# Fused convolution and quantized SwiGLU on eight cores: the first down products placed in the fourth group's scan, other rooms for tiles and a table, weight loads in halves

## The chip, the cores and the metric
The kernel runs on the 8 cores of one Trainium2 chip. Each core does one eighth of the work, with no exchange between cores. The metric is the device time of the slowest core in microseconds. Before the change it is 207.28 us, the median of 3 runs (207.03 to 207.59). A profile is one further execution, and its rows are from the slowest core unless another is named.

## The reference
The input `x` has 32 sequences of 128 channels with 2048 positions. Each channel is convolved along its positions with a long kernel, the sum of 64 damped complex modes, a mask by length is applied, and the result goes through a feed-forward part with dynamic quantization. The output is `x` plus that.

```python
K = 2.0 * einsum('hn,hnl->hl', Ct, exp(P)).real          # per channel, 2048 taps
y = irfft(rfft(u) * rfft(K))[..., :L] + u * D[:, None]   # causal convolution, then masked by length
qg, sg = dynamic_quant(x_flat, inv_gate)                 # row maximum / 127, rounded to integers
gate = quant_gemm(qg, sg, w_gate, s_wgate)               # 2048 -> 1024
up = quant_gemm(qu, su, w_up, s_wup)                     # 2048 -> 1024
inter = clip(silu(gate) * up, -10, 10)
qi, si = dynamic_quant(inter, inv_inter)
out = quant_gemm(qi, si, w_down, s_wdown)                # 1024 -> 2048
return x + out
```

## The kernel before, in words
A core has 16 channels in four groups of four. A group is 4 channels x 32 sequences = 128 rows of 2048 positions, which is one full set of partitions for the feed-forward part. The groups go through a pipeline of two parts.

**Convolution of group g.** Four tiles of x (256 KB, one per channel) are loaded by `load_x` into staging slots (`x_slots`, `SLOT`), and split into a high and a low f16 half by `high_part` on ScalarE and `low_part` on VectorE or GpSimd. A slot is free for the next tile when `low_part` of the one before is done. Tables are made per group: the decay table `d` (`make_d`, GpSimd), its f16 halves `tab_c` (`high_c`, `low_c`), `tab_b` (product `turn_b` on TensorE, halves by `high_b` and `low_b`), and `tab_t`, which `load_t` reads back from a scratch tensor in HBM (512 KB). `states(g)` sums each block into states; six `double(g, n)` then carry the states on from block to block. Each is twelve small products on TensorE, then `high_states` on ScalarE and `low_states` on VectorE, and only then can the next one start. This chain of rounds is the scan. `within` and `from_states` give the convolved rows in PSUM, and `y_rows` copies them.

**Feed-forward part of group m.** `turn_y` transposes; `scaled`, `largest` and `scale` on VectorE find the row maxima for gate and up; `rounded_gate` (ScalarE) and `rounded_up` (GpSimd) round; `turn_q` and `turned_q` transpose back. `gate_up(m, n)` is one half (512 columns, 16 products) of gate (n = 0, 1) or up (n = 2, 3). `gate`, `silu`, `weighted`, `up` and `inner` form the inner rows, `turn_inner` and `turned_inner` transpose them to `qiT`, and `down(m, n)` gives 512 of the 2048 output columns in 8 products. `result` scales and adds the residual, which `residual` loads, and `store` writes.

**Order.** Every engine's list of instructions is written out by hand and runs in order; semaphores are the only link. All small loads and the stores are issued on SP's queue, and an issue that waits for a semaphore holds all later issues. The three weight matrices are read as f32 and cast to bf16 by GpSimd's software queue: `load_w` for gate and up (9 transfers of 4 or 2 of the 16 blocks), `load_wd` for down (5 transfers). The last three of wd are issued only when the room of group 1's tables, which lies in wd, is free: after `conv_done` reaches 8. `down(0, 0)` waits for all five (`wd_in`).

**Before, around the change** (the end of TensorE's list shows it): `gate_up(1, 0)`, `turn_y(2)`, `turn_inner(0)`, `gate_up(1, 1)`, then `down(0, 0)`, `down(0, 1)`, `turn_b(3)`, `down(0, 2)`, `down(0, 3)`, `states(3)` and the scan of group 3, whose doubles stand inside `gate_up(1, 2)` and `gate_up(1, 3)`. Tiles 14 and 15 of x (channels 2 and 3 of group 3) use slots 1 and 0 again. The table of group 3 goes to the room of `tab_t`, which also holds `qiT`, so its load waits for all of `down(0, n)`. Lines in the rows: L1540 double, L1695 down, L1635 gate and up, L1500 turn_b, L1528 states, L1563 and L1566 within, L1576 from_states, L1593 turn_y, L1612 turn_q, L1668 turn_inner, L1719 spread of a parameter row, L510 wd's issue, L542 low_part, L633 low_c, L726 high_b, L753 rounded_gate, L1258 scaled, L1265 largest, L1303 inner, L1340 result.

Of the kernel before, what the change touches and what calls it, by code (L numbers as in the profile page):

```python
# [23 lines left out]
CPG = P // B  # L24
# [33 lines left out]
def program(nc, x_tok, x_conv, lens, params, d_row, w_gate, s_gate, w_up, s_up, w_down, s_down, inv_gate, inv_up,  # L58
            inv_inter, out):
    ctx = ExitStack()  # L60
    with ctx:
# [110 lines left out]
        SLOT = (0, 1, 2, 3, 4, 5, 6, 7, 0, 1, 8, 0, 1, 0, 1, 0)  # L172
# [10 lines left out]
        tab_t_of = [(tab_t1 if g == 1 else tab_t[:, :, :, :]).rearrange("p a b c -> p a (b c)").rearrange(  # L183
# [100 lines left out]
        dn_ps = [SS + MM] + [MM + YY] * (TAIL - 1) + [SS + MM, YY + SS + MM]  # L284
# [57 lines left out]
        x_in = [sem(f"x_in{s}") for s in range(2 * CPG + 1)]  # L342
# [54 lines left out]
        def _(sp):  # L397
            def load_x(g, c):

                n = CPG * g + c  # L400
                if SLOT[n] == 8:

                    sp.wait_ge(spread_done, ROWS)
                if slot_before(n) >= 0:
                    sp.wait_ge(u_lo, slot_before(n) + 1)
                sp.dma_start(x_slots[SLOT[n]], x_conv[n, :, :]).then_inc(x_in[SLOT[n]], 16)  # L406

# [6 lines left out]
            def residual(m, n):  # L414
# [3 lines left out]
                elif n == 0:  # L418

                    sp.wait_ge(spread_done, SPREADS)  # L420
# [47 lines left out]
            residual(0, 0)  # L468
            residual(0, 1)
            for c in range(CPG):  # L470
                load_x(3, c)
            residual(0, 2)
            residual(0, 3)
            store(0, 0)
            store(0, 1)

            sp.wait_ge(dn_done, 4)
            load_t(3)
# [17 lines left out]
        def _(pool):  # L496
# [7 lines left out]
            def load_w(g, k, count=4):  # L504
                w, src, landed = ((wg, w_gate, wg_in), (wu, w_up, wu_in))[g]
                pool.dma_start(w[:, k:k + count, :], src[k:k + count, :, :].rearrange("k p n -> p k n")
                               ).then_inc(landed[k // 4], 16)
# [176 lines left out]
            low_part(3, 3)  # L684
            weighted(1, 0)
            weighted(1, 1)
            rotation(3)
# [14 lines left out]
        def _(act):  # L702
# [161 lines left out]
            high_states(0, 4)  # L864
            high_c_half(1, 0, d1_ready, c1_hi)
            high_states(0, 5)
            high_states(0, 6)
            spread(1)
# [50 lines left out]
            y_rows(2, 3)  # L919
            turned_q(1, 1)  # L920
            rounded_inner(0)
            high_c(3)
            turned_inner(0)
            high_part(3, 2)
            high_part(3, 3)
            silu(1, 0)
            silu(1, 1)
            high_b(3, 0)
            high_b(3, 1)
            rounded_gate(2)  # L930
            for n in range(4):
                high_states(3, n)
            turned_q(2, 0)
            for n in range(4, STATES):
                high_states(3, n)
# [20 lines left out]
        def _(dve):  # L956
# [442 lines left out]
            scaled(2, 0)  # L1399
            dve.wait_ge(qT_done, 8)  # L1400
# [3 lines left out]
            result(0, 0)  # L1404
            result(0, 1)
            low_b(3, 0)
            low_b(3, 1)
            largest(2, 0)
            scale(2, 0)
            largest(2, 1)  # L1410
            scale(2, 1)
            low_states(3, 0)
            result(0, 2)
            low_states(3, 1)
            result(0, 3)
            low_states(3, 2)
            low_states(3, 3)
            up(1, 0)
            inner(1, 0)
            low_states(3, 4)  # L1420
# [7 lines left out]
            scale_inner(1)  # L1428
            dve.wait_ge(qiT_done, 4)
# [38 lines left out]
        def _(pe):  # L1468
# [38 lines left out]
            def states(g):  # L1507
# [8 lines left out]
                if g == 3:  # L1516

                    pe.wait_ge(o_ready, 2)
# [97 lines left out]
            def gate_up(m, n, steps={}):  # L1616
# [13 lines left out]
                for k in range(NB):  # L1630
                    if half == 0 and k % (NB // 2) == 0:
                        pe.wait_ge(qT_sb, 4 * m + 2 * g + k // (NB // 2) + 1)
                    if m == 0 and n == 0 and k % 4 == 0:
                        pe.wait_ge(wg_in[k // 4], 32 if k == 8 else 16)
# [7 lines left out]
            def up_both(m, steps):  # L1642

                pe.wait_ge(y_ready, 2 * CPG)
                for k in range(NB):
                    if k % 4 == 0:
                        pe.wait_ge(wu_in[k // 4], 16)
# [11 lines left out]
            def turn_inner(m):  # L1659
                pe.wait_ge(ti_ready, m + 1)  # L1660

                if m == TAIL:
# [11 lines left out]
            def down(m, n):  # L1674
# [4 lines left out]
                if m == 0 and n >= 2:  # L1679

                    pe.wait_ge(g_scaled, n + 1)
# [7 lines left out]
                for k in range(KIN):  # L1689
                    if n == 0 and k % (KIN // 2) == 0:  # L1690
                        pe.wait_ge(qiT_sb, 2 * m + k // (KIN // 2) + 1)
                    if m == TAIL and n == 3 and k == TURN_AT:
# [3 lines left out]
                                     start=(k == 0), stop=(k == KIN - 1))  # L1696
                last.then_inc(dn_done, 1)
# [47 lines left out]
            double(0, 3)  # L1745
            within(0, 0)
            double(0, 4)
            within(0, 1)
            double(0, 5)
            spread(12, 13)  # L1750
# [40 lines left out]
            turn_inner(0)  # L1791
            gate_up(1, 1)
            down(0, 0)
# [75 lines left out]
```

## Time and profile before
| | |
|---|---|
| median of 3 runs | 207.28 us |
| profiled execution | 208.5 us, span of its slowest core 206.7 us |
| spans of the eight cores | 196.8, 205.6, 206.5, 206.7, 198.7, 204.9, 202.3, 205.4 us |
| busy on core 3 | TensorE 180.2 us, VectorE 140.5, ScalarE 91.7, GpSimd 83.7 |
| DMA on core 3 | 28.11 MB landed: software queue 12.58 MB, hardware queue 15.29 MB |

The span goes from a core's first instruction to its last, and the profiled execution's time is longer by what lies around it. TensorE's busy time counts matmuls from issue to modelled end, so neighbours overlap a little. The software queue's megabytes are counted as they land (bf16); the reads are twice that.

### The profile page before, as it was taken

The page shows a single profiled execution, that of the slowest core. Times are in us where ns is not written, and L with a number is a line of the kernel's source. Part 1 is how long each engine was busy: PE and PEld are TensorE (multiplying, and loading weights), DVE is VectorE, ACT ScalarE, POOL GpSimd, SP SyncE. Part 2 cuts the span into 40 slices and gives each one's busy share as a digit, 9 for nine tenths or more (in the row PEclk, how much of TensorE's full clock was granted, in tenths as well). Part 3 has the DMA queues.
Part 4 walks back from the last instruction along what each step waited for, and adds up shares of the span by engine and source line. Part 5 has one row for each costly group of instructions (what it writes and reads, how often), then busy time and mean ns, then how long its engine had stood idle before and what let it go on. Part 6 is the DMA issues. An engine that isn't in the chain of part 4 may idle for free.

```text
span 206.7 us, 3591 instructions; the slowest of 8 cores (196.8 to 206.7 us)
## 1 busy us (share of the span) xinstructions
PE 180.2 (87%) x1368; PEld 102.8 (50%) x1368; DVE 140.5 (68%) x295; ACT 91.7 (44%) x169; POOL 83.7 (40%) x106
## 2 busy tenths in 40 slices
PE   1999697969969999898896599998999999999980
PEld 0333184447545498355662256466744545544440
DVE  6999996965994322969939059955299956258550
ACT  2499963545676383246572313355601254310200
POOL 7649405203965935940562560300000070040970
PEclk9999999999999999999999669999999999999997
DMA  2999994999999999999999211886004795000565
GB/s 67 188 158 236 187 191 86 163 178 209 153 215 189 171 205 154 173 152 155 174 189 211 98 51 55 148 163 92 6 0 101 121 210 179 0 2 3 120 182 104
DMA packets 14711, 28.11 MB, mean 136 GB/s; under 512 B 1740, under 2 KB 4060, under 8 KB 14438
## 3 DMA queue, kind: packets, MB, share of 16 engines
q0 software_dynamic: 5344, 12.58, 40.4%
q1 hardware_dynamic: 9350, 15.29, 32.5%
q8 instruction: 11, 0.18, 0.3%
q14 instruction: 6, 0.05, 0.1%
HBM read 36.24 MB, written 4.22 MB: 196 GB/s over the span
## 4 chain that ended last, share of the span: by engine, by line
PE 47%; DMA 26%; DVE 10%; SPq 6%; ACT 4%; issue 4%; POOL 0%; POOLq 0%
DMA wd<-w_down 17%; PE y_ps L1635 10%; DMA inv_gu<-x_conv 9%; PE mm_ps L1635 7%; PE s_ps L1695 6%; PE y_ps L1695 3%; PE mm_ps L1695 3%; DVE amax L1265 3%; PE y_ps L1576 3%; PE y_ps L1563 3%; SPq L448 2%; PE tp_ps L1612 2%; PE s_ps L1635 2%; PE s_ps L1540 2%; SPq L406 2%
## 5 line engine op out<-in xcount | busy, mean ns | idle before, releaser
L648 POOL TENSOR_SCALAR xs<-xs,rs 128x2048 f32<-128x2048 f32 x4 | 7.9, 1970 | 50.6 <-DVE rs L1274 50.6
L1258 DVE TENSOR_TENSOR xs<-tp_ps,inv_gu 128x1024 f32<-128x1024 bf16 x16 | 18.6, 1218 | 9.3 <-PE tp_ps L1593 9.3
L1635 PE MATMUL y_ps<-wu,qT 128*128 128x512 bf16 x96 | 22.0, 379 | 0.0
L1635 PE MATMUL mm_ps<-wg,qT 128*128 128x512 bf16 x96 | 21.4, 379 | 0.0
L1265 DVE TENSOR_REDUCE amax<-xs 128x1 f32<-128x2048 f32 x8 | 18.2, 2276 | 0.0
L1695 PE MATMUL s_ps<-wd,tab_t 128*128 128x512 bf16 (+1 forms) x48 | 13.0, 435 | 4.4 <-DMA wd<-w_down 4.4
L770 ACT ACTIVATE qT<-tp_ps 128x1024 bf16<-128x1024 int16 x14 | 13.7, 1020 | 6.3 <-PE tp_ps L1612 6.1
L736 ACT ACTIVATE xst<-s_ps,sign 128x128 f16<-128x128 f32 x21 | 7.7, 365 | 18.2 <-PE s_ps L1540 16.5
L1136 DVE SCALAR_TENSOR_TENSOR xst<-s_ps,sign,xst 128x128 f16<-128x128 f32 x21 | 7.3, 347 | 11.8 <-ACT xst L736 11.8
L643 POOL TENSOR_TENSOR q_gate<-q_gate,sw_u 128x512 f32<-128x512 f32 x8 | 10.0, 1272 | 11.9 <-ACT q_gate L777 11.9
L1635 PEld LDWEIGHTS mm_ps<-wg,qT 128*128 128x128 bf16 x96 | 9.3, 98 | 10.6
L1635 PEld LDWEIGHTS y_ps<-wu,qT 128*128 128x128 bf16 x96 | 8.9, 97 | 9.5
L747 ACT ACTIVATE y<-y_ps 128x512 bf16<-128x512 f32 x16 | 9.3, 599 | 8.4 <-PE y_ps L1576 8.4
L753 ACT ACTIVATE xs<-xs,rs 128x2048 f32<-128x2048 f32 x3 | 6.0, 2002 | 14.8 <-DVE rs L1274 14.8
L1540 PEld LDWEIGHTS s_ps<-xst,lam 128*128 128x128 f16 x216 | 7.0, 96 | 10.3 <-issue 9.8
L1695 PE MATMUL mm_ps<-wd,tab_t 128*128 128x512 bf16 (+1 forms) x56 | 12.0, 364 | 0.0
L1540 PE MATMUL s_ps<-xst,lam 128*128 128x32 f16 x216 | 8.1, 176 | 3.8 <-DVE xst L1136 3.6
L1695 PEld LDWEIGHTS s_ps<-wd,tab_t 128*128 128x128 bf16 x48 | 5.4, 114 | 11.9 <-DMA wd<-w_down 4.9
L1713 PE MATMUL tp_ps<-wd,pick 10*128 10x512 f32 x8 | 7.4, 1072 | 4.3 <-DMA wd<-s_down 4.3
L1563 PE MATMUL y_ps<-u,tab_t 128*128 128x512 f16 x36 | 9.7, 378 | 0.9 <-ACT y L747 0.9
L1576 PE MATMUL y_ps<-xst,tab_c 128*128 128x224 f16 x72 | 8.6, 259 | 1.9 <-issue 1.9
L708 ACT ACTIVATE u<-x_stage 128x512 f16<-128x512 f32 x9 | 5.4, 624 | 10.4 <-DMA x_stage<-x_conv 10.4
(245 smaller groups left out, 399.2 us busy)
## 6 DMA issues: line engine op xcount, KB each, us to landing
wu<-w_up POOLq DMA_DIRECT2D x4, 1024.0 KB, 42.0
wg<-w_gate POOLq DMA_DIRECT2D x3, 1024.0 KB, 18.4
wd<-w_down POOLq DMA_DIRECT2D x3, 1024.0 KB, 26.1
x_stage<-x_conv SPq DMA_DIRECT2D x9, 256.0 KB, 9.7
inv_gu<-x_tok SPq DMA_DIRECT2D x2, 1024.0 KB, 10.5
out<-inv_gu SPq DMA_DIRECT2D x7, 256.0 KB, 4.1
tab_t<-kpad SPq DMA_DIRECT2D x3, 512.0 KB, 6.3
qT<-x_conv SPq DMA_DIRECT2D x4, 256.0 KB, 9.7
```

The source lines that it names most:

```text
L643: pool.tensor_tensor(out=gate, in0=gate, in1=sw_u[:, part], op=ALU.mult).then_inc(weighed, 1)
L648: pool.tensor_scalar(xs[:, 1, :], xs[:, 1, :], rs[:, 1:2], ROUND, ALU.mult, ALU.add).then_inc(t_ready[1], 1)
L736: act.activation(xst_of[g][:, 0, :, B * a:B * b], s_of[g][:, :, B * a:B * b], ACT.Copy, scale=sign[:, 0:1]).then_inc(x_hi[g % 2], 1)
L747: act.activation(y[:, :, c, :], y_ps[:, c % 2, :].rearrange("p (i b) -> p i b", b=B), ACT.Copy, scale=1.0 / KSCALE).then_inc(y_ready, 1)
L770: act.activation(qT[:, n // 2, 8 * (n % 2):8 * (n % 2) + 8, :].rearrange("p k t -> p (k t)"), qT_ps[i][n].bitcast(I16), ACT.Copy).then_inc ...
L1258: last = dve.tensor_tensor(out=xs[:, g, part], in0=tp_ps[:, half, :], in1=inv_gu[:, g, part], op=ALU.mult)
L1265: dve.tensor_reduce(amax[:, g:g + 1], xs[:, g, :], axis=AX.X, op=ALU.max, apply_absolute_value=True).then_inc(amax_ready, 1)
L1540: last = pe.matmul(s_of[g][:, c, B * n + B:B * n + 2 * B], lam_of[g][:, w, c, :, :].rearrange("p f n -> p (f n)"), xst_of[g][:, v, c, B * ...
L1563: pe.matmul(y_ps[:, s, :], tab_t_g[:, c, 0:P, w], u[:, c, v, :], start=(w == 0 and v == 0), stop=False, skip_group_check=True)
L1576: last = pe.matmul(blocks(y_ps[:, s, :], 2 + odd, STATES), tab_c[:, c, w, P * odd:P * odd + P], xst[:, v, c, :].rearrange("p (k b) -> p k ...
L1635: last = pe.matmul(gu_ps[m][n], qT[:, g, k, :], w[:, k, 512 * half:512 * half + 512], start=(k == 0), stop=(k == NB - 1))
L1695: last = pe.matmul(dn_ps[m][n][:, 0:width], qiT_of[m % 2][:, k, :], wd[:, k, first:first + width], start=(k == 0), stop=(k == KIN - 1))
```

## The change
The four `down(0, n)` are taken from their place ahead of group 3's states and put behind `gate_up(1, 2)` and behind `turn_q(2, 1)`; the doubles of group 3 are spread over `gate_up(1, 2)`, `down(0, 0)`, `down(0, 1)` and `gate_up(1, 3)`. All four use the PSUM room MM. The lists of the other engines follow. Tiles 14 and 15 of x get slots in `xo`; group 3's table goes to the room of `d_last`; the x tiles of group 3 are issued after `states(2)`, and group 0's residual after that table. `load_w` issues two blocks at a time, 16 transfers of 512 KB. One spread of a parameter row and two doubles of group 0 change places.

```diff
@@ -169,7 +169,8 @@
         x_slots += [inv_gu[:, 1, QUARTER * n:QUARTER * n + QUARTER] for n in (2, 3)]
         rows_room = early(2 * 512, F32)
         x_slots += [rows_room]
-        SLOT = (0, 1, 2, 3, 4, 5, 6, 7, 0, 1, 8, 0, 1, 0, 1, 0)
+        x_slots += [xo[:, n, :] for n in range(2)]
+        SLOT = (0, 1, 2, 3, 4, 5, 6, 7, 0, 1, 8, 0, 1, 0, 9, 10)
...
-        tab_t_of = [(tab_t1 if g == 1 else tab_t[:, :, :, :]).rearrange("p a b c -> p a (b c)").rearrange(
+        tab_t_of = [(tab_t1 if g % 2 else tab_t[:, :, :, :]).rearrange("p a b c -> p a (b c)").rearrange(
...
-        dn_ps = [SS + MM] + [MM + YY] * (TAIL - 1) + [SS + MM, YY + SS + MM]
+        dn_ps = [MM + MM] + [MM + YY] * (TAIL - 1) + [SS + MM, YY + SS + MM]
...
-        x_in = [sem(f"x_in{s}") for s in range(2 * CPG + 1)]
+        x_in = [sem(f"x_in{s}") for s in range(2 * CPG + 3)]
@@ -401,6 +402,9 @@
                 if SLOT[n] == 8:
 
                     sp.wait_ge(spread_done, ROWS)
+                if SLOT[n] > 8:
+
+                    sp.wait_ge(spread_done, SPREADS)
                 if slot_before(n) >= 0:
                     sp.wait_ge(u_lo, slot_before(n) + 1)
                 sp.dma_start(x_slots[SLOT[n]], x_conv[n, :, :]).then_inc(x_in[SLOT[n]], 16)
@@ -415,9 +419,9 @@
 
                 if m > 0:
                     sp.wait_ge(o_out[n], 16 * m)
-                elif n == 0:
-
-                    sp.wait_ge(spread_done, SPREADS)
+                elif n < 2:
+
+                    sp.wait_ge(u_lo, 3 * CPG + 3 + n)
                 elif n == 2:
 
                     sp.wait_ge(d_ready, GROUPS - 2)
@@ -465,17 +469,15 @@
             sp.wait_ge(conv_done, CPG)
             load_t(2)
             load_x(2, CPG - 1)
-            residual(0, 0)
-            residual(0, 1)
+            sp.wait_ge(s_done, 3 * CPG)
             for c in range(CPG):
                 load_x(3, c)
-            residual(0, 2)
-            residual(0, 3)
+            sp.wait_ge(d_ready, GROUPS - 2)
+            load_t(3)
+            for n in range(4):
+                residual(0, n)
             store(0, 0)
             store(0, 1)
-
-            sp.wait_ge(dn_done, 4)
-            load_t(3)
             store(0, 2)
             store(0, 3)
...
@@ -503,8 +505,9 @@
 
             def load_w(g, k, count=4):
                 w, src, landed = ((wg, w_gate, wg_in), (wu, w_up, wu_in))[g]
-                pool.dma_start(w[:, k:k + count, :], src[k:k + count, :, :].rearrange("k p n -> p k n")
-                               ).then_inc(landed[k // 4], 16)
+                for at in range(k, k + count, 2):
+                    pool.dma_start(w[:, at:at + 2, :], src[at:at + 2, :, :].rearrange("k p n -> p k n")
+                                   ).then_inc(landed[k // 4], 16)
...
@@ -682,9 +685,9 @@
             pool.wait_ge(u_lo, 3 * CPG + 2)
             low_part(3, 2)
             low_part(3, 3)
+            rotation(3)
             weighted(1, 0)
             weighted(1, 1)
-            rotation(3)
             rounded_up(2)
...
             high_states(0, 4)
+            spread(1)
             high_c_half(1, 0, d1_ready, c1_hi)
             high_states(0, 5)
             high_states(0, 6)
-            spread(1)
             high_c_half(1, 1, d1_ready, c1_hi)
...
             high_part(3, 1)
             y_rows(2, 2)
             y_rows(2, 3)
+            high_c(3)
             turned_q(1, 1)
             rounded_inner(0)
-            high_c(3)
-            turned_inner(0)
             high_part(3, 2)
             high_part(3, 3)
+            turned_inner(0)
+            high_b(3, 0)
+            high_b(3, 1)
             silu(1, 0)
             silu(1, 1)
-            high_b(3, 0)
-            high_b(3, 1)
+            high_states(3, 0)
+            high_states(3, 1)
             rounded_gate(2)
-            for n in range(4):
-                high_states(3, n)
-            turned_q(2, 0)
-            for n in range(4, STATES):
-                high_states(3, n)
+            high_states(3, 2)
+            high_states(3, 3)
+            turned_q(2, 0, 0, 1)
+            high_states(3, 4)
+            turned_q(2, 0, 1, 2)
+            high_states(3, 5)
+            high_states(3, 6)
             turned_q(2, 1)
...
             low_part(3, 1)
             dve.wait_ge(qT_done, 6)
             scaled(2, 0)
+            low_b(3, 0)
+            low_b(3, 1)
             dve.wait_ge(qT_done, 8)
             scaled(2, 1)
             gate(1, 0)
             gate(1, 1)
-            result(0, 0)
-            result(0, 1)
-            low_b(3, 0)
-            low_b(3, 1)
+            low_states(3, 0)
             largest(2, 0)
             scale(2, 0)
+            low_states(3, 1)
             largest(2, 1)
             scale(2, 1)
-            low_states(3, 0)
-            result(0, 2)
-            low_states(3, 1)
-            result(0, 3)
             low_states(3, 2)
+            result(0, 0)
             low_states(3, 3)
             up(1, 0)
+            low_states(3, 4)
+            result(0, 1)
             inner(1, 0)
-            low_states(3, 4)
             low_states(3, 5)
             up(1, 1)
             low_states(3, 6)
...
             scale_inner(1)
+            result(0, 2)
+            result(0, 3)
             dve.wait_ge(qiT_done, 4)
             scaled(3, 0)
...
                 if g == 3:
 
-                    pe.wait_ge(o_ready, 2)
+                    pe.wait_ge(qiT_sb, 2)
...
-                        pe.wait_ge(wg_in[k // 4], 32 if k == 8 else 16)
+                        pe.wait_ge(wg_in[k // 4], 32)
...
-                        pe.wait_ge(wu_in[k // 4], 16)
+                        pe.wait_ge(wu_in[k // 4], 32)
...
@@ -1659,6 +1666,8 @@
             def turn_inner(m):
                 pe.wait_ge(ti_ready, m + 1)
 
+                if m == 1:
+                    pe.wait_ge(o_ready, 4)
                 if m == TAIL:
...
-            def down(m, n):
+            def down(m, n, steps={}):
                 if n == 0:
                     if m == 0:
                         pe.wait_ge(wd_in, 16 * 5)
 
-                if m == 0 and n >= 2:
-
-                    pe.wait_ge(g_scaled, n + 1)
+                if m == 0 and n < 2:
+
+                    pe.wait_ge(g_scaled, n + 3)
+                elif m == 0:
+
+                    pe.wait_ge(o_ready, n - 1)
...
                     last = pe.matmul(dn_ps[m][n][:, 0:width], qiT_of[m % 2][:, k, :], wd[:, k, first:first + width],
                                      start=(k == 0), stop=(k == KIN - 1))
+                    if k in steps:
+
+                        double(*steps[k])
                 last.then_inc(dn_done, 1)
...
             spread(11, 12)
             double(0, 3)
+            spread(12, 13)
+            double(0, 4)
             within(0, 0)
-            double(0, 4)
+            double(0, 5)
             within(0, 1)
-            double(0, 5)
-            spread(12, 13)
             from_states(0, 0)
             from_states(0, 1)
...
@@ -1789,19 +1804,18 @@
             gate_up(1, 0)
             turn_y(2)
             turn_inner(0)
+            turn_b(3)
             gate_up(1, 1)
-            down(0, 0)
-            down(0, 1)
-            turn_b(3)
+            states(3)
+            gate_up(1, 2, {5: (3, 0)})
+            down(0, 0, {0: (3, 1)})
+            down(0, 1, {2: (3, 2)})
+            turn_q(2, 0)
+            gate_up(1, 3, {0: (3, 3), 7: (3, 4), 14: (3, 5)})
+            turn_q(2, 1)
             down(0, 2)
             down(0, 3)
-            states(3)
-            gate_up(1, 2, {3: (3, 0), 9: (3, 1), 15: (3, 2)})
-            turn_q(2, 0)
-            gate_up(1, 3, {2: (3, 3), 10: (3, 4)})
-            turn_q(2, 1)
             within(3, 0)
-            double(3, 5)
             within(3, 1)
             from_states(3, 0)
```

## Rows read from the trace of the kernel before

**Rows 1.** The page's first line.
```profile
span 206.7 us, 3591 instructions; the slowest of 8 cores (196.8 to 206.7 us)
```

**Rows 2.** The chain of waits, core 3: start us, us, what.
```profile
81.09 35.04 DMA wd<-w_down
```

**Rows 3.** Timeline of TensorE, core 3: start, us, line, out<-in, count [idle before].
```profile
41.68 1.10 PE L1719 MATMUL tp_ps<-xo,xs 128*128 128x512 f32 x2
...
102.46 1.05 PE L1612 MATMUL tp_ps<-ident,xs 128*128 128x128 bf16 x16 [1.00 <-issue]
...
116.17 6.57 PE L1695 MATMUL s_ps<-wd,tab_t 128*128 128x512 bf16 x16 [4.41 <-DMA wd<-w_down]
...
123.92 3.62 PE L1695 MATMUL mm_ps<-wd,tab_t 128*128 128x512 bf16 x16
...
131.01 0.45 PE L1540 MATMUL s_ps<-xst,lam 128*128 128x32 f16 x12 [0.30 <-DVE xst L1136]
...
144.74 0.81 PE L1563 MATMUL y_ps<-u,tab_t 128*128 128x512 f16 x3 [0.69 <-ACT y L747]
...
149.59 3.62 PE L1695 MATMUL mm_ps<-wd,tab_t 128*128 128x512 bf16 x16
```

**Rows 4.** Busy time by windows: us, engines' busy us, granted clock, DMA share, GB/s.
```profile
116.17:122.74 6.57, 6.57 (x19) 2.49 (x20) 1.45 (x2) 1.46 (x3) 5.59 (x5) 0.54 0.11 40
```

**Rows 5.** Timeline of TensorE on core 2, `turn_q(1, 1)` and `down(0, 0)`.
```profile
103.20 1.05 PE L1612 MATMUL tp_ps<-ident,xs 128*128 128x128 bf16 x16 [1.00 <-issue]
...
117.46 5.06 PE L1695 MATMUL s_ps<-wd,tab_t 128*128 128x512 bf16 x16 [4.95 <-DMA wd<-w_down]
```

**Rows 6.** DMA queues from 57 to 72 us: packets, MB, share of 16 engines.
```profile
q0 software_dynamic: 842, 1.67, 73.5%
q1 hardware_dynamic: 838, 1.19, 33.1%
```

**Rows 7.** DMA queues from 81.5 to 90 us.
```profile
q0 software_dynamic: 554, 1.37, 105.5%
```

**Rows 8.** Timeline of GpSimd, core 3.
```profile
49.80 3.82 POOL L612 TENSOR_TENSOR wd<-z_room 128x1024 f32<-128x1024 f32 x2 [12.15 <-DVE wd L1150]
...
69.61 1.34 POOL L510 DMA_DIRECT2D wd<-w_down  x2
...
79.62 2.04 POOL L510 DMA_DIRECT2D wd<-w_down  x3 [5.50 <-PE y_ps L1576]
...
107.10 2.14 POOL L633 TENSOR_TENSOR tab_c<-tab_b,tab_c 128x1024 f16<-128x1024 f32 x1 [1.86 <-ACT tab_c L721]
112.94 1.15 POOL L542 TENSOR_TENSOR u<-x_stage,u 128x512 f16<-128x512 f32 x1 [3.70 <-ACT u L708]
```

**Rows 9.** wd's first four issues, each in its window: KB, us to landing.
```profile
wd<-w_down POOLq DMA_DIRECT2D x1, 1024.0 KB, 26.1
...
wd<-w_down POOLq DMA_DIRECT2D x1, 512.0 KB, 28.3
...
wd<-w_down POOLq DMA_DIRECT2D x1, 1024.0 KB, 25.2
...
wd<-w_down POOLq DMA_DIRECT2D x1, 1024.0 KB, 31.6
```

**Rows 10.** Timeline of ScalarE, core 3.
```profile
123.45 1.27 ACT L726 ACTIVATE tab_b<-y_ps 128x512 f16<-128x512 f32 x2 [5.83 <-PE y_ps L1500]
128.08 2.00 ACT L753 ACTIVATE xs<-xs,rs 128x2048 f32<-128x2048 f32 x1 [3.35 <-DVE rs L1274]
```

**Rows 11.** Timeline of VectorE, core 3.
```profile
107.52 4.62 DVE L1258 TENSOR_TENSOR xs<-tp_ps,inv_gu 128x1024 f32<-128x1024 bf16 x4 [3.18 <-PE tp_ps L1593]
...
125.38 2.27 DVE L1265 TENSOR_REDUCE amax<-xs 128x1 f32<-128x2048 f32 x1
...
130.78 0.75 DVE L1340 SCALAR_TENSOR_TENSOR mm_ps<-mm_ps,sc_i,sw_d 128x512 f32<-128x512 f32 x1
...
136.28 0.46 DVE L1303 TENSOR_SCALAR q_gate<-q_gate 128x512 bf16<-128x512 bf16 x1
```

## The prediction
> **What bounds the kernel now.** I read the page's first line, the chain of waits, TensorE's instructions in order of time, the clock by windows, and the DMA queues. The profiled execution took 208.5 us, its slowest core spans 206.7 [rows 1]; the median of the runs shown is 207.28, so a gain in the span is taken off 207.28.
> The chain shows one long transfer: the last piece of wd, issued at 81.1, 35.0 us under way [rows 2]. TensorE runs into it at 116.17: `down(0, 0)` starts after 4.41 us of idleness, and the 16 products of `down(0, 0)` and `down(0, 1)` need 6.57 us, where the next 16 need 3.62 [rows 3]. The granted clock of that stretch was 0.54, about the lower of TensorE's two levels (1.2 of 2.4 GHz), after the wait [rows 4]. From 149.59 on, `down(1, 0)` to the end, TensorE has no wait in the timeline; the rest, 57.1 us (206.7 - 149.6), moves as a block with whatever happens before it. So what counts is the stretch from `turn_q(1, 1)` at 102.46 to 149.59: 47.1 us [rows 3].
> Core 2 is the other late one: its `turn_q(1, 1)` starts at 103.20, 0.74 later than core 3's, and its wd lands at 117.46 [rows 5].
>
> **The change part by part.**
> *TensorE's work in the stretch.* The change reorders it; no product is added or removed. A timeline row ends about 0.16 us after the next can start (102.46 with 1.05 us would end at 103.51; sixteen products of 512 columns take 3.62 in the row, 3.46 from start to start), so each printed wait is 0.16 longer from start to start. Waits there: 4.57 before wd, 0.46 at `double(3, 0)`, 0.85 before `within(3, 2)`, and 2.95 lost to the clock (6.57 - 3.62) [rows 3]. 47.1 less these 8.8 is 38.3 us of work, a 0.4 us wait ahead of `turn_y(3)` left inside.
> *When wd is wanted.* 0.216 us for 512 columns gives 0.89 for `turn_q`, 3.46 for half of gate or up, 1.3 for `turn_b(3)` (24 x 128 columns), 2.3 for `states(3)` (24 x 224); a double takes 0.30 [rows 3]. From 102.46: `gate_up(1, 0)` 103.35, `turn_y(2)` 106.8, `turn_inner(0)` 107.7, `turn_b(3)` 108.15, `gate_up(1, 1)` 109.45, `states(3)` 112.9, `gate_up(1, 2)` 115.2 with one double inside, `down(0, 0)` 119.0. On core 2 it is 119.8. wd landed at 116.2 and 117.5, so the wait goes, with 2.3 to 2.8 us to spare, if wd's landing stays.
> *Does it stay?* From 57 to 72 the software queue moved 1.67 MB beside 1.19 MB of the hardware queue [rows 6]; alone (81.5 to 90) 1.37 MB [rows 7]. That is 0.111 against 0.161 MB per us: 1 MB of hardware traffic costs the weights 0.63 MB, or 3.9 us. Before, nine 256 KB tiles (2.36 MB) went beside them from 57 us on. After, five x tiles and the 0.52 MB table, 1.83 MB, and the four residual quarters only from about 108.5. Without these wd lands at 116.1 - 0.53 x 3.9 = 114.1; with them between 116 (half of them by then) and 118.2 (all). I take 116.6, and core 2's 1.3 later, 117.9 against 119.8: hidden.
> *Sixteen transfers.* Seven more issues on POOL at 0.67 each (1.34 for two). Five fall before POOL's 12.15 us of idleness ahead of 49.80 [rows 8]; the two early ones lie before waits on VectorE; uncovered they would cost 1.3. In the queue: pieces of wd issued at 69.6, 70.3, 79.6 and 80.3 [rows 8] landed 26.1, 28.3, 25.2 and 31.6 later [rows 9], that is 95.7, 98.6, 104.8 and 111.9: 2.9 us for the half-size one, 6.2 for the whole one after it. Two halves cost no more than a whole: 0 per extra transfer. Upper bound: the last, a half too, landed at 116.1 [rows 2], 4.2 us after a whole that took 7.1, or 1.3 for each extra one. I take 0, since the first pair had the queue nearly to itself.
> *Table and low table ahead of `states(3)`.* `low_c(3)` on POOL began at 107.10 after 1.86 us on ScalarE's `high_c(3)` [rows 8]; `high_c(3)` now precedes `turned_q(1, 1)`, which waits for TensorE anyway, so `low_c(3)` runs 105.25 to 107.4, ahead of `turn_b(3)` at 108.15. The x tiles of channels 14 and 15 held `low_part` until 112.94 and later [rows 8], because they waited for staging slots; in the rooms of xo all four are issued at about 81.5 and should land at 91 to 101 (four tiles of 0.262 MB at 0.079 MB per us, the first 10 us after its issue, an estimate from the hardware queue's rate) [rows 6]. `low_part(3, 3)` then ends at 109.7. `high_b` and `low_b` take 1.27 and about the same [rows 10]; VectorE first finishes half of `scaled(2)` (4.62 for four, from 107.52) [rows 11], so tab_b stands at 111.1, 1.8 us ahead of `states(3)`.
> *The six doubles.* Each round is double, ScalarE, VectorE, double. New waits, worked out along the queues from the rows' durations: `double(3, 2)`, wanted at 121.6, has `largest(2, 1)` (2.27 us) [rows 11] in VectorE's queue until 121.6 and `rounded_gate(2)` (2.00) [rows 10] in ScalarE's until 120.8 ahead of its round: 0.4. `double(3, 5)`, wanted at 128.2, has `result(0, 1)` and `inner(1, 0)`, four instructions of 0.46 to 0.75 us [rows 11], ahead: 0.6. `within(3, 2)` waits 0.3 for y, where 0.85 stood. Sum 1.3. Ends: 0, or 0.85 at each of six doubles (the longest of the stretch) [rows 3], 5.1.
> *Other waits.* `down(0, 2)` and `down(0, 3)` wait for `result(0, 0)` and `result(0, 1)`, about 123.4 and 127.3, wanted at 130.3 and 132.0; `turn_inner(1)` for `result(0, 3)`, 136.7, wanted at 140.2. All of TensorE is queued behind them, so only a slip of 3 us or more on VectorE would count. On SP the residual now waits for `low_part(3, 2)`, ahead of the stores; the first result wants it at 122.7, it is issued near 108.5. The clock loss goes with the wait. `spread(12, 13)` moves between two doubles where TensorE waited for VectorE; worth 0, at most its own 1.10 [rows 3].
> *Sum.* 38.3 + 1.3 = 39.6. Core 3 reaches `down(1, 0)` at 142.1 instead of 149.6 (-7.5, span 199.2); core 2 at 142.8, span 199.9. The slowest core goes from 206.7 to 199.9, -6.8: 207.28 - 6.8 = 200.5 us, about 201.7 for a profiled execution.
>
> **The rivals.**
> *A tight scan.* The wait for wd goes, and doubles wait instead, 0.5 us each and `double(3, 5)` a microsecond. For it: two of the gaps are seven products, 1.5 us, against a round that cost TensorE 0.46 even with VectorE just freed. Against: the other gaps are over 2 us. About 203.
> *wd still late.* The x tiles and the table now all fall into wd's own stretch, and landing slips to 121 on core 2: 1.2 us of wait, some lower clock; 202.5 to 203. For it: 1.57 MB in a burst. Against: the weights get 57 to 81 nearly for themselves. With a landing at 123 and the whole clock loss, nothing is gained.
> *Slower: the queue pays for each transfer.* Every extra transfer costs the upper bound, 1.3 us: 9.1 us, wd at 125.7, TensorE waits 6.7 at `down(0, 0)` and loses 2.95 to the clock again: 207.28 - 6.8 + 9.65 = 210.1. It decides from 0.9 us for each (landing at 122.9). The first half transfer speaks against it [rows 9], the last for it [rows 2].
> The Trainium skill's page "DMA: Bandwidth & Descriptors", counts about 2 us fixed for each transfer (section "Anatomy of one DMA — SWDGE (gpsimd) path") and advises 1 MiB or more in each (section "Rules for kernel authors"). As a cost in the queue that would be 14 us for seven, and a time near 215 (an estimate from that page). The trace does not agree while the queue is full, 2.9 us against 6.2.
>
> **How the numbers follow.** Forecast 0.74 (198.8 to 202), tight scan 0.11, wd late 0.08, the slower rival 0.05, and 0.02 that it comes out even. 0.3% (0.6 us) is about what can be told from no change here. Faster: 0.92; same 0.02; slower 0.06, the last including early delays that I do not see. The range reaches from no new wait and core 2 a little nearer to core 3 (198.0) to a tight scan near its upper end (204.0).
>
> **What would show it.** Right: no idle time at `down(0, 0)`, its products at 3.5 us for 16, clock near 1.00 from 103 to the end, `states(3)` starting near 113 with no wait, `down(1, 0)` near 142 to 143, wd landing at 114 to 118, waits of at most 0.6 at `double(3, 2)` and `double(3, 5)`. Wrong: wd landing after 120, `states(3)` held by a late x tile or tab_b, more than 3 us of waits in the six doubles, or a late start of `turn_q(1, 1)`.

## The result, and the profile after the change

The changed kernel takes 201.14 us (median; 199.22 to 202.77) beside 207.44 for the kernel before: ratio 0.967, 95% interval 0.959 to 0.974. A second measurement gave 200.59 us, ratio 0.969 (0.964 to 0.974). Predicted were 200.5 us, between 198.0 and 204.0. The profiled execution took 201.56 us. Some executions fall into a slower state of the chip, 202.77 here: the ratios are of the others alone, and the profiles of the rooms alone and of e10_first below show slower ones.

From the page of the kernel after: span, TensorE's line, the granted clock and the DMA share in 40 slices, the chain of waits, and the weights' issues.
```profile
span 200.0 us, 3585 instructions; the slowest of 8 cores (194.3 to 200.0 us)
...
PE 178.1 (89%) x1353; PEld 103.1 (52%) x1368; DVE 139.7 (70%) x295; ACT 92.0 (46%) x169; POOL 88.5 (44%) x113
...
PEclk9999999997999999999999999999999999999997
DMA  3979993999999999999999930112603690000244
...
PE 51%; DMA 15%; DVE 13%; SPq 7%; ACT 4%; issue 4%; POOL 4%; POOLq 0%
...
wu<-w_up POOLq DMA_DIRECT2D x8, 512.0 KB, 36.0
wd<-w_down POOLq DMA_DIRECT2D x3, 1024.0 KB, 21.6
```
The span is 6.7 us below that of [rows 1]. The long transfer of wd [rows 2] has left the chain, and the clock has no dip where `down(0, 0)` runs; ahead of the last slice, where TensorE is done, it dips once, in the tenth (45 to 50 us), of which more below.

The timeline of TensorE after, on core 6, the slowest (start, us, line, operation, count; idle time before it in brackets); it answers to [rows 3, 5].
```profile
104.92 1.05 PE L1619 MATMUL tp_ps<-ident,xs 128*128 128x128 bf16 x16 [1.00 <-issue]
...
115.40 2.46 PE L1535 MATMUL s_ps<-u,tab_b 128*128 128x224 f16 x24
...
121.45 0.38 PE L1707 MATMUL mm_ps<-wd,tab_t 128*128 128x512 bf16 x1
121.67 0.46 PE L1547 MATMUL s_ps<-xst,lam 128*128 128x32 f16 x12
121.97 2.32 PE L1707 MATMUL mm_ps<-wd,tab_t 128*128 128x512 bf16 x10
124.45 0.45 PE L1547 MATMUL s_ps<-xst,lam 128*128 128x32 f16 x12 [0.17 <-DVE xst L1143]
124.75 1.24 PE L1707 MATMUL mm_ps<-wd,tab_t 128*128 128x512 bf16 x5
...
131.07 0.45 PE L1547 MATMUL s_ps<-xst,lam 128*128 128x32 f16 x12 [0.34 <-DVE xst L1143]
...
139.39 0.81 PE L1570 MATMUL y_ps<-u,d_last 128*128 128x512 f16 x3 [0.20 <-ACT y L750]
...
144.46 3.40 PE L1707 MATMUL mm_ps<-wd,tab_t 128*128 128x512 bf16 x15
```
`states(3)` and `down(0, 0)` start with nothing in brackets. Between two doubles, ten down products (seven of `down(0, 0)`, three of `down(0, 1)`) take 2.32 us, which is 0.232 each in the row and 0.216 from start to start. The last line is `down(1, 0)`; where its first record is missing, as here, it is put 0.90 us behind the start of `turn_y(3)` below (143.34 here, so 144.24), as on the cores whose records are whole.

Windows of the same core (us; busy time of TensorE, its weight loads, VectorE, ScalarE, GpSimd; granted clock; DMA share; GB/s); they answer to [rows 4].
```profile
115.00:121.00 6.00, 5.94 (x52) 4.13 (x52) 4.78 (x6) 2.00 (x4) 2.50 (x2) 1.00 0.25 90
121.00:130.00 9.00, 8.78 (x95) 5.01 (x95) 7.64 (x16) 5.23 (x7) 1.97 (x1) 1.00 0.09 31
```
The clock is 1.00 where it was 0.54.

With two marks, the starts of `turn_q(1, 1)` and of `down(1, 0)`, each core's span falls into a start, a stretch and a tail. From the profiles, eight cores each:

| kernel | `turn_q(1, 1)` starts, us (mean) | to `down(1, 0)`, us | to the end, us |
|---|---|---|---|
| before | 99.8 to 103.5 (102.0) | 41.5 to 47.3 | 55.4 to 57.1 |
| after | 99.2 to 104.9 (100.9) | 39.3 | 55.7 to 55.9 |
| after, again | 99.1 to 102.5 (100.8) | 39.3 | 55.7 to 55.9 |
| whole transfers | 100.8 to 105.8 (102.7) | 39.3 | 55.7 to 56.4 |
| first two gate transfers halved | 98.9 to 106.8 (101.6) | 39.3 | 55.7 to 56.9 |
| later transfers halved | 99.7 to 102.7 (101.7) | 39.3 | 55.7 to 57.3 |
| halves alone | 98.7 to 101.9 (100.5) | 40.5 to 46.0 | 55.5 to 56.4 |
| unread products | 99.2 to 103.5 (101.7) | 43.3 to 44.3 | 55.5 to 56.0 |
| rooms alone | 100.2 to 106.5 (103.3) | 40.0 to 46.4 | 55.7 to 56.5 |
| old staging slots | 98.7 to 102.0 (100.4) | 41.1 to 44.6 | 55.7 to 56.9 |
| late wd | 98.9 to 102.8 (100.8) | 42.5 to 45.2 | 55.7 to 56.7 |
| later wd | 98.9 to 103.2 (101.0) | 50.2 to 52.0 | 55.7 to 55.9 |

The stretch is what the change was about, and after it all eight cores agree within 0.02 us (39.32 to 39.34). The start now makes the difference between cores: the slowest core is the one that is late at `turn_q(1, 1)`.

### The profile page after: what moved, and what is told of

It is laid out like the page before. It is cut to its first block, busy times and chain, and to the rows that moved or that the text cites. A ratio compares the mean times of both kernels' runs of the same rounds, so it can differ in the third digit from the quotient of the medians.

```text
span 200.0 us, 3585 instructions; the slowest of 8 cores (194.3 to 200.0 us)
## 1 busy us (share of the span) xinstructions
PE 178.1 (89%) x1353; PEld 103.1 (52%) x1368; DVE 139.7 (70%) x295; ACT 92.0 (46%) x169; POOL 88.5 (44%) x113
## 4 chain that ended last, share of the span: by engine, by line
PE 51%; DMA 15%; DVE 13%; SPq 7%; ACT 4%; issue 4%; POOL 4%; POOLq 0%
PE mm_ps L1642 10%; DMA inv_gu<-x_conv 8%; PE y_ps L1642 7%; DMA x_stage<-x_conv 7%; PE mm_ps L1707 6%; PE y_ps L1570 4%; PE y_ps L1707 3%; DVE amax L1272 3%; PE s_ps L1707 3%; PE y_ps L1583 3%; PE tp_ps L1619 3%; SPq L452 3%; PE s_ps L1535 2%; DVE xs L1265 2%; PE s_ps L1547 2%
## 5 line engine op out<-in xcount | busy, mean ns | idle before, releaser
L1642 PE MATMUL y_ps<-wu,qT 128*128 128x512 bf16 x92 | 21.0, 379 | 0.1
L1642 PE MATMUL mm_ps<-wg,qT 128*128 128x512 bf16 x92 | 20.8, 379 | 0.2
L1707 PE MATMUL mm_ps<-wd,tab_t 128*128 128x512 bf16 (+1 forms) x71 | 15.8, 367 | 0.1
L739 ACT ACTIVATE xst<-s_ps,sign 128x128 f16<-128x128 f32 x21 | 7.6, 364 | 14.9 <-PE s_ps L1547 13.0
L1583 PE MATMUL y_ps<-xst,tab_c 128*128 128x224 f16 x72 | 9.1, 270 | 2.5 <-issue 2.5
L509 POOL DMA_DIRECT2D wg<-w_gate x8 | 6.1, 762 | 11.2 <-DMA kpad<-q_gate 10.6
L1707 PEld LDWEIGHTS mm_ps<-wd,tab_t 128*128 128x128 bf16 x72 | 6.8, 98 | 6.5
L780 ACT ACTIVATE q_gate<-q_gate 128x512 f32<-128x512 f32 x8 | 5.0, 630 | 10.4 <-DVE q_gate L1289 10.3
L1583 PEld LDWEIGHTS y_ps<-xst,tab_c 128*128 128x128 f16 x72 | 7.1, 102 | 3.4 <-issue 2.7
## 6 DMA issues: line engine op xcount, KB each, us to landing
tab_t<-kpad SPq DMA_DIRECT2D x2, 512.0 KB, 10.8
```

The costliest lines, as they stand in the source:

```text
L739: act.activation(xst_of[g][:, 0, :, B * a:B * b], s_of[g][:, :, B * a:B * b], ACT.Copy, scale=sign[:, 0:1]).then_inc(x_hi[g % 2], 1)
L1583: last = pe.matmul(blocks(y_ps[:, s, :], 2 + odd, STATES), tab_c[:, c, w, P * odd:P * odd + P], xst[:, v, c, :].rearrange("p (k b) -> p k ...
L1642: last = pe.matmul(gu_ps[m][n], qT[:, g, k, :], w[:, k, 512 * half:512 * half + 512], start=(k == 0), stop=(k == NB - 1))
L1707: last = pe.matmul(dn_ps[m][n][:, 0:width], qiT_of[m % 2][:, k, :], wd[:, k, first:first + width], start=(k == 0), stop=(k == KIN - 1))
```

## The experiments

**The changed kernel again (a_again)**, beside the kernels with whole transfers and with `turn_q(1, 1)` inside.

> The changed kernel as it is, as the base of this group. Theory (the wait for wd is gone and about 39.3 us stand between turn_q(1, 1) and down(1, 0) on every core): about 200 to 201.5 us, ratio to before near 0.967. What is left over between runs should lie ahead of turn_q(1, 1), not behind it.

200.59 us (199.1 to 202.09), ratio 0.969 (0.964 to 0.974). The stretch is the same as in the first profile; the slowest start is 102.5 us, not 104.9.

**Unread products ahead of `down(0, 0)` (e3_busy).** The kernel before, with 17 products that nothing reads in the place of the wait.
```diff
             gate_up(1, 1)
+            keep_busy(17)
             down(0, 0)
```


> The kernel before with 17 products put before down(0, 0) that nobody reads (3.7 us of work), so that TensorE does not stand idle while wd is on its way. Theory (of the loss at down(0, 0), 4.4 us is the wait and about 3 us the lower clock after it): down(0, 0) starts when it did, but its products take 3.6 us for 16 instead of 6.6, granted clock 1.00, and the kernel gains 2 to 3 us: 204.3 to 205.5. Rival (the slow products have another cause, such as the weights' landing or reads of a room still being written): they stay at 6 us, no change.

205.22 us, ratio 0.991 (0.987 to 0.995). Timeline of TensorE and a window, core 2:
```profile
112.59 3.83 PE L1707 MATMUL y_ps<-qT,ident 128*128 128x512 bf16 x17
116.26 3.62 PE L1695 MATMUL s_ps<-wd,tab_t 128*128 128x512 bf16 x16
```
```profile
116.20:119.70 3.50, 3.50 (x18) 1.57 (x16) 1.45 (x2) 1.23 (x3) 3.23 (x3) 1.00 0.04 13
```
The first sixteen down products need 3.62 us and not 6.57 [rows 3], at clock 1.00 and not 0.54 [rows 4]: the slow products of before came from the wait. Reads of a wd still landing do not explain them: on core 4 here TensorE was idle for 0.90 us behind the unread products until wd landed, and the sixteen that began right then took 3.63 us. The sum closes: 47.1 on core 3 before, less 4.57 of wait and 2.95 of clock, plus 3.67 (112.59 to 116.26) of unread products, is 43.25; measured 43.3 on six cores, of them core 3; the other two still wait for wd. Without the 3.67 it would be 39.6, within 0.3 of the stretch after. So useful work in that place, which is what the change puts there, is worth wait and clock together.

**Halves alone, and whole transfers alone (e2_halves, e1_whole).** The first is the kernel before with gate and up weights in halves, the second the kernel after with nine transfers as before. The edit of the second, in part (TensorE's waits for the weights follow it):
```diff
-                for at in range(k, k + count, 2):
-                    pool.dma_start(w[:, at:at + 2, :], ...
+                pool.dma_start(w[:, k:k + count, :], ...
```


> The kernel before with gate and up weights in 16 transfers of half the size, nothing else. Theory (no cost and no gain per transfer): within 0.5% of before, wd landing 116 to 117.5 and TensorE still waiting 3 to 5 us at down(0, 0). Rival (up to 1.3 us for each extra transfer): wd lands up to 9 us later, 6 to 10 us slower. Other rival (halves are what gains): 2 us or more faster.

> The changed kernel with gate and up weights in 9 transfers of 1 MB or 0.5 MB again, the halves undone. Theory (an extra transfer costs the queue nothing while it is full): the same as the changed kernel within 0.5%, wd landing within 1.5 us of where it lands with halves. Rival (each extra transfer costs the queue up to 1.3 us): wd lands up to 9 us earlier, but that is hidden, so the time still stays. Second rival (halves help the small loads in between): 1 to 2 us slower, with later x tiles.

Halves alone: 205.91 us, ratio 0.995 (0.992 to 0.998). Whole transfers: 202.03 us, ratio 0.974 (0.969 to 0.980), where the changed kernel in the same comparison had 0.969 (0.964 to 0.974): these two intervals overlap. Both point to about 1 us for the halves, the first with an interval clear of 1, the second not clear of noise. With whole transfers wd is not late on any core, and the stretch stays at 39.3, so the halves aren't needed for hiding wd. They act ahead of it: `turn_q(1, 1)` starts at 100.4 to 101.0 us in the mean of the cores in the six profiles above with all halves, and at 101.7 to 103.3 in the four with whole transfers. ScalarE on core 1 in group 0, first with whole transfers, then in the kernel after:
```profile
31.00 0.63 ACT L710 ACTIVATE wd<-inv_gu 128x512 f16<-128x512 f32 x1 [0.17 <-DMA inv_gu<-x_conv]
33.15 0.63 ACT L710 ACTIVATE wd<-inv_gu 128x512 f16<-128x512 f32 x1 [1.52 <-DMA inv_gu<-x_conv]
33.69 0.35 ACT L738 ACTIVATE xst<-s_ps,sign 128x128 f16<-128x128 f32 x1
```
```profile
29.10 1.14 ACT L711 ACTIVATE wd<-qT 128x512 f16<-128x512 f32 x2
30.14 1.14 ACT L711 ACTIVATE wd<-inv_gu 128x512 f16<-128x512 f32 x2
31.72 0.37 ACT L739 ACTIVATE xst<-s_ps,sign 128x128 f16<-128x128 f32 x1 [0.44 <-PE s_ps L1535]
```
The last x tiles of group 1 come over SP's queue while the gate weights are under way. ScalarE takes them in ahead of the first round of group 0 (L738, L739), and waits for them 1.4 us a core (mean of eight) with whole transfers and 1.1 in the kernel before, against 0.8 and 0.6 in the two profiles of the changed kernel. `double(0, 0)` starts at 34.0 to 34.1 us in the mean in the four profiles with whole transfers, and at 33.0 to 33.5 in the six with halves.

**Which halves (e10_first, e11_rest).** The kernel after, with only the two gate transfers issued before 12 us halved, or only those issued from 33 us on. The edit of the first, in part (TensorE's waits follow it):
```diff
-                for at in range(k, k + count, 2):
+                size = 2 if g == 0 and k < 8 else count
+                for at in range(k, k + count, size):
```


> The changed kernel, in which only the two gate transfers issued before 12 us are halved; the four up transfers and the last gate transfer (issued from 33 us on) are whole. Theory: halving acts on the early loads that share the engines with those two transfers, so double(0, 0) of group 0 starts at about 33.0 us in the mean of the cores (34.0 with all transfers whole) and the time is that of the changed kernel, 200.6 to 201.1 us. Rival: halving acts through the later transfers (tables and x tiles from 33 us on): then double(0, 0) is near 34.0 here and the time near 202.0, as with all transfers whole. No wait at down(0, 0) by either.

> The counterpart: the first two gate transfers whole, all those issued from 33 us on halved. Theory (early transfers count): double(0, 0) at about 34.0 us in the mean of the cores and 201.6 to 202.2 us. Rival (later transfers count): 200.6 to 201.1 us, and the x tile (2, 3) and the tables of groups 1 and 2 no longer late, though double(0, 0) is at 34.0. If both count, each of the two kernels lies between, near 201.4.

200.54 us (ratio 0.969, 0.965 to 0.974) and 200.10 us (0.968, 0.963 to 0.972): the times do not tell either from the kernel with all halves. `double(0, 0)` starts at 33.3 us in the mean of the first and at 33.8 of the second, so the early transfers do move it, by some 0.7 us. But `turn_q(1, 1)` starts at 101.6 and 101.7 in the mean, between 100.9 (all halves) and 102.7 (whole). That fits a part of the gain for each, and it does not prove it: a mean over eight cores of one execution, with 99 to 107 among the cores, is no sharper than half a microsecond. The theory that only the early transfers count is not borne out by the times, and which of them makes the microsecond stays open.

**Rooms alone (e6_rooms).** The order of the engines as before, with the x tiles, the table and the loads of SP as after.

> The kernel before with the changed rooms and SP's changed order alone (x tiles 14 and 15 in xo, group 3's table in d_last, residual later), every engine's list otherwise as before. Theory (the order on TensorE is what takes the wait away; the rooms only make it possible): wd lands 2 to 5 us earlier because the small loads go at other times, TensorE waits 0 to 3 us, 202 to 206 us. Rival (SP's order alone gives the gain by landing wd in time): 199.5 to 201. Other rival: no change.

206.09 us, ratio 0.994 (0.990 to 0.999). TensorE on core 3:
```profile
116.20 5.31 PE L1697 MATMUL s_ps<-wd,tab_t 128*128 128x512 bf16 x16 [3.38 <-DMA wd<-w_down]
```
wd comes 12.7 us behind `turn_q(1, 1)` on core 3 (116.20 less 103.5) where it came 13.7 behind (116.17 less 102.46) [rows 3]; 1 us less of wait, and 1.3 less of clock (6.57 to 5.31). The landing 2 to 5 us earlier that was expected did not come (116.20 against 116.17), and the waits over the eight cores are 0 to 3.9 us, where they were 1.7 to 5.0. `down(0, 0)` is still wanted at the old place, so most of the wait stays. The rooms for the two x tiles are what the new order needs, as the next experiment shows; the table's room was not tried without the others.

**Old staging slots (e4_slots).** The kernel after, with x tiles 14 and 15 in the slots of before.
```diff
-SLOT = (0, 1, 2, 3, 4, 5, 6, 7, 0, 1, 8, 0, 1, 0, 9, 10)
+SLOT = (0, 1, 2, 3, 4, 5, 6, 7, 0, 1, 8, 0, 1, 0, 1, 0)
```


> The changed kernel with x tiles 14 and 15 in the two old staging slots. Theory (the new order needs the tiles early): they are issued only when low_part(3, 0) and low_part(3, 1) are done, near turn_q(1, 1), and land 9 to 12 us later; ScalarE waits in high_part(3, 3) with turned_inner(0) and high_b(3) behind it, states(3) starts 4 to 8 us late, and the time is 204.5 to 209. Rival (there is slack, the tiles still come in time): within 1 us of the changed kernel.

204.74 us, ratio 0.990 (0.984 to 0.996): about two thirds of the gain are gone. TensorE, then ScalarE and VectorE, on core 1:
```profile
115.97 2.46 PE L1535 MATMUL s_ps<-u,tab_b 128*128 128x224 f16 x24 [3.33 <-DVE tab_b L1151]
...
120.90 0.45 PE L1547 MATMUL s_ps<-xst,lam 128*128 128x32 f16 x12 [1.18 <-DVE xst L1143]
...
123.36 0.38 PE L1707 MATMUL mm_ps<-wd,tab_t 128*128 128x512 bf16 x1
```
```profile
110.69 0.63 ACT L711 ACTIVATE u<-x_stage 128x512 f16<-128x512 f32 x1 [5.07 <-DMA x_stage<-x_conv]
112.46 0.63 ACT L711 ACTIVATE u<-x_stage 128x512 f16<-128x512 f32 x1 [1.14 <-DMA x_stage<-x_conv]
...
113.95 1.09 ACT L729 ACTIVATE tab_b<-y_ps 128x512 f16<-128x512 f32 x2
```
```profile
114.58 1.29 DVE L1151 TENSOR_TENSOR tab_b<-y_ps,tab_b 128x512 f16<-128x512 f32 x2 [5.16 <-ACT tab_b L729]
```
The wait has only moved. ScalarE stands 5.07 us in front of a late x tile with `high_b(3)` (L729) queued behind it; the table tab_b is 3.3 us late, and `states(3)` with all that follows on TensorE is late with it (4 to 8 us had been expected). The stretch is 44.4 us on this core against 39.3.

**wd late on purpose (e5_late_wd, e9_later_wd).** The kernel after, with the last 512 KB of wd issued behind `weighted(1, 1)`, or behind `rounded_up(2)`, on GpSimd.
```diff
             load_wd(2, 2)
-            load_wd(4, 1)
...
             weighted(1, 1)
+            load_wd(4, 1)
```


> The changed kernel with the last piece of wd (512 KB) issued behind weighted(1, 1) on GpSimd, about 14.8 us after turn_q(1, 1) where it stood 21.5 us ahead of it. The transfer then has the queue to itself and lands some 4 to 6 us after its issue (an estimate: 0.5 MB at the 0.161 MB per us of the queue alone, and 1 to 3 us ahead of the data), against a wanted time 16.5 us after turn_q(1, 1): a wait of 2.5 to 4.5 us at down(0, 0) on every core. If a late wd costs its wait alone, the time is 3 to 4 us above the changed kernel's, about 204; if the clock falls behind the wait as it did before the change, 5 to 6 us, about 206.5.

> As the kernel with the late wd, but its last piece behind rounded_up(2), about 21 us after turn_q(1, 1): a wait of 8.5 to 10.5 us at down(0, 0). By the wait alone 209 to 211 us; with the clock loss behind it (2.95 us in the kernel before, after 4.41 us of waiting) 212 to 214.

204.80 and 211.68 us, one execution each. TensorE on core 3, first the late one with a window, then the later one:
```profile
122.41 0.61 PE L1707 MATMUL mm_ps<-wd,tab_t 128*128 128x512 bf16 x1 [3.34 <-DMA wd<-w_down]
...
123.17 4.43 PE L1707 MATMUL mm_ps<-wd,tab_t 128*128 128x512 bf16 x10
```
```profile
122.00:128.00 6.00, 5.59 (x36) 2.48 (x37) 1.80 (x3) 0.41 (x2) 1.58 (x1) 0.50 0.00 0
```
```profile
127.92 0.61 PE L1707 MATMUL mm_ps<-wd,tab_t 128*128 128x512 bf16 x1 [9.69 <-DMA wd<-w_down]
...
128.69 3.38 PE L1707 MATMUL mm_ps<-wd,tab_t 128*128 128x512 bf16 x10
```
The waits are of the expected size, 3.1 to 3.9 and 9.7 to 10.7 us. Behind them the ten products take 4.43 and 3.38 us instead of 2.32. On core 3 the stretch grows by 5.8 (45.1) and 10.8 (50.2), of which 3.5 and 9.9 is wait from start to start; so some 2.6 and 1.3 us is clock, once the 0.33 for `double(3, 2)`, which now waits no more, is added. That the longer wait cost less holds on this core only: worked out in the same way over the eight cores, the clock cost 0 to 2.6 us behind the shorter wait (1.6 in the mean) and 1.3 to 2.6 behind the longer (2.0). Both times lie between the two cases of their expectations, the wait alone and the wait with all of the 2.95. A wd that is late thus brings back the wait on every core, and the clock loss on all but one (core 6 of the late wd).

**Two further edits (e8_inside, e7_three).** In the first `turn_q(1, 1)` stands behind the sixth product of `gate_up(1, 0)`; in the second also `high_part(1, 3)` stands behind two rounds of group 0's scan on ScalarE, and x tile (2, 3) is loaded early into the room of qT.
```diff
-            turn_q(1, 1)
-            gate_up(1, 0)
+            gate_up(1, 0, {5: ("turn_q", 1, 1)})
```


> The changed kernel with only turn_q(1, 1) moved inside gate_up(1, 0). Theory: the 1.0 us wait ahead of turn_q(1, 1) goes on every core, 0.7 to 1.0 us faster than the changed kernel, if turn_b(3) does not wait for low_c(3) instead (0.3 us at most by the rows). Rival: VectorE or GpSimd is late next, and the whole 1.0 us comes back as a wait before turn_b(3) or states(3): no change.

> The changed kernel with three more edits: ScalarE's split of x tile 7 placed behind two rounds of group 0's scan; the last x tile of group 2 in a room of qT and loaded early; turn_q(1, 1) put inside gate_up(1, 0) so that its 1.0 us wait is covered. Theory: the third takes 1.0 us from every core, the first two 0.5 to 2 us from cores where a tile lands late: 198.0 to 199.3 us. Rival (the slowest core is set by when instructions and tiles come in early on, whatever the order): within 0.5 us of the changed kernel.

199.91 us (ratio 0.966, 0.961 to 0.971) and 199.61 us (0.964, 0.959 to 0.969), where the changed kernel in the same comparison has 0.969 (0.964 to 0.974). Both lie ahead of it, by less than can be told. For the first the trace shows what it gains, on core 0:
```profile
100.73 0.74 PE L1583 MATMUL y_ps<-xst,tab_c 128*128 128x224 f16 x6
101.52 1.24 PE L1642 MATMUL mm_ps<-wg,qT 128*128 128x512 bf16 x5
102.60 1.06 PE L1619 MATMUL tp_ps<-ident,xs 128*128 128x128 bf16 x16
103.49 2.32 PE L1642 MATMUL mm_ps<-wg,qT 128*128 128x512 bf16 x10
```
The 1.00 us ahead of `turn_q(1, 1)` is gone, and from the row at 100.73 to `down(1, 0)` it takes 40.4 us (141.09), 0.7 less than the 41.05 of the kernel after on core 6 (103.19 to 144.24). The two edits in group 0 gave nothing that shows behind them: `double(0, 0)` comes at 32.6 us in the mean, but `gate_up(1, 0)` at 100.1, against 99.6 without them.

## Why the prediction was right, and where it was not

*The stretch.* 39.6 us from `turn_q(1, 1)` to `down(1, 0)` was forecast, 39.3 measured, on eight cores in each of five profiles that keep the new order and an early wd. The wait went, and with it the clock loss, as the unread products and the late wd show from both sides.

*New waits.* The places were right, and the sizes nearly: printed are 0.17, 0.34 and 0.20 us at `double(3, 2)`, `double(3, 5)` and `within(3, 2)`, with the 0.16 that a printed wait is short of its cost from start to start 0.33, 0.50 and 0.36 (0.4, 0.6 and 0.3 predicted), 1.2 in all against 1.3. A tight scan didn't come.

*The table ahead of `states(3)`.* GpSimd, ScalarE and VectorE of the kernel after, core 6; they answer to [rows 8, 10, 11]:
```profile
107.67 2.12 POOL L636 TENSOR_TENSOR tab_c<-tab_b,tab_c 128x1024 f16<-128x1024 f32 x1
109.76 2.27 POOL L545 TENSOR_TENSOR u<-xo,u 128x512 f16<-128x512 f32 x2
```
```profile
111.55 1.19 ACT L729 ACTIVATE tab_b<-y_ps 128x512 f16<-128x512 f32 x2
```
```profile
112.25 1.28 DVE L1151 TENSOR_TENSOR tab_b<-y_ps,tab_b 128x512 f16<-128x512 f32 x2
```
tab_b is there at 113.5, 8.6 us behind `turn_q(1, 1)` at 104.9 (8.6 predicted: 111.1 less 102.46) and 1.9 ahead of `states(3)` (1.8 predicted). In this stretch none of the engines waits for an x tile.

*wd's landing.* Predicted: 14.1 us behind `turn_q(1, 1)` (116.6 less 102.46), wanted at 16.5. In the profile after, the last piece lands 9.2 to 15.6 behind it, 11.3 in the mean, and `down(0, 0)` starts 16.5 behind it. So the step is right on the worst core (core 3, 116.8) and 3 us too late for the mean. The margin is 0.9 us on that core and 7.2 on core 6. wd still late had some ground after all: one core was 0.9 us from it.

*Sixteen transfers.* This step was mis-sized. They were put at 0, with bounds on the cost alone, and brought about a microsecond. The rival in which the queue pays 1.3 us for each transfer has fallen: by it wd lands 9 us later with halves alone, and `down(0, 0)`, which waits for wd on all eight cores there and before, started at 112.7 us in the mean against 115.1. The fixed 2 us for each, from the Trainium skill's page "DMA: Bandwidth & Descriptors" (section "Anatomy of one DMA — SWDGE (gpsimd) path"), which the prediction weighed, would, taken as a cost in the queue, have made it 14 us slower (an estimate from that page); halves alone measured 0.2% to 0.8% faster.

*The sum.* 199.9 was forecast for the slowest core's span and 200.0 measured, but by other parts. Forecast for core 2: 103.2 (start) + 39.6 + 57.1 (tail). Measured on core 6: 104.9 + 39.3 + 55.8. Two steps behind the number missed, the start by 1.7 us and the tail by 1.3, and that they cancelled is luck. First, the 57.1 was not a property of the work: VectorE's last row on core 3 before, and on core 6 after, is
```profile
201.37 0.42 DVE L1350 TENSOR_TENSOR inv_gu<-mm_ps,inv_gu 128x256 f32<-128x256 f32 x1
```
```profile
196.02 0.42 DVE L1357 TENSOR_TENSOR inv_gu<-mm_ps,inv_gu 128x256 f32<-128x256 f32 x1
```
so 4.9 us (206.7 less 201.8) and 3.6 us (200.0 less 196.4) lie between it and the end: the last store took longer on cores 2 and 3 of that execution; on its other six 3.3 to 3.8 us lie there, and in one later profile 5 us on two cores (later transfers halved). Second, the starts were taken as fixed, and they are not; a late start of `turn_q(1, 1)`, which the prediction named as a sign of being wrong, did come on core 6. Core 6 after, TensorE in group 0's `from_states(0, 1)` and behind it:
```profile
42.48 0.94 PE L1583 MATMUL y_ps<-xst,tab_c 128*128 128x224 f16 x8
45.97 0.54 PE L1583 MATMUL y_ps<-xst,tab_c 128*128 128x224 f16 x4 [2.55 <-issue]
46.35 1.04 PE L1734 MATMUL tp_ps<-xo,xs 128*128 128x512 f32 x2
47.22 1.41 PE L1570 MATMUL y_ps<-u,tab_t 128*128 128x512 f16 x3
48.43 0.84 PE L1573 MATMUL y_ps<-u,tab_t 128*128 128x256 f16 x3
```
Four products wait 2.55 us, put down to no engine and no load of data, and the clock falls behind it: 1.41 us for three products of 512 columns that take 0.81 elsewhere. That is the dip of the tenth slice on the page. Five other cores of the same execution have no such idle time there; in the kernel before it was 0 to 1.92 us. The traces show what comes just ahead of its end: one 16 KB transfer on the instruction queue (q8). On core 6 it landed at 44.42, 1.55 us before the products went on. Over all fourteen profiles TensorE stands at this same product for more than 0.3 us on 54 of 112 cores, and each time it goes on 1.0 to 1.6 us behind that landing. So it seems to wait for its own instructions; that is read from times that go together, and no run changed it.

## What to carry to other kernels

Fill a wait for a weight with work that is ready, rather than hurry the weight; then trace what the work that moved forward needs in its turn (here the table, two tiles and their rooms), since a wait only moves if one of these is late. When every core shows the same length for a stretch, look at when they enter it: that sets the slowest core from then on. Divide a span at two marks into start, stretch and tail, on all cores, before taking one core's rest as a block.

## What was not expected of the hardware

Waits of one length cost the clock different amounts. In the kernel with the old staging slots, `states(3)` on core 1 took its usual 2.46 us behind a wait of 3.33 (above); on core 6 of the same execution it took 1.66 more:
```profile
115.35 4.12 PE L1535 MATMUL s_ps<-u,tab_b 128*128 128x224 f16 x24 [3.43 <-DVE tab_b L1151]
```
Behind wd it is the same: on core 6 of the late wd a wait of 3.37 us cost nothing, on core 3 one of 3.34 cost 2.6; and in the kernel before core 2 lost 1.44 behind 4.95 (5.06 less 3.62), core 3 2.95 behind 4.41 [rows 3, 5]. So a clock loss read from one wait, as the 2.95 was, bounds another only roughly.
